# Fused two-layer decoder, float32, one core: the low parts of the expert up weights taken by GpSimd, the gate's and experts' loads issued first, the first rounding column in two halves

### What is the reference?

```python
x = _layernorm(x + _L0_attn_ref(...))      # gated scan
x = _layernorm(x + _L0_xattn_ref(...))     # long convolution
x = _layernorm(x + _L0_ffn_ref(...))       # selected low-rank update
x = _layernorm(x + _L1_attn_ref(...))      # causal attention
x = _layernorm(x + _L1_xattn_ref(...))     # self and cross attention with fp8 linears
x = _layernorm(x + _L1_ffn_ref(...))       # experts

def _div_clamp_fp8(x, scale):
    y = jnp.clip(x.astype(jnp.float32) / scale, -FP8_MAX, FP8_MAX)
    y = y.astype(jnp.bfloat16).astype(jnp.float32)
    return _fp8_roundtrip(y)

def _L1_ffn_ref(hidden_states, w_gate, w1, w3, w2):
    x = hidden_states.reshape(-1, H)
    logits = SOFTCAP * jnp.tanh((x @ w_gate) / SOFTCAP)
    probs = jax.nn.softmax(logits, axis=-1)
    _, idx = jax.lax.top_k(probs, TOPK)
    mask = jax.nn.one_hot(idx, E, dtype=probs.dtype).sum(-2)
    weights = probs * mask
    out = jnp.zeros_like(x)
    for e in range(E):
        h = jax.nn.silu(x @ w1[e]) * (x @ w3[e])
        out = out + h @ w2[e] * weights[:, e:e + 1]
    return out.reshape(orig_shape)
```

### Which lines change?

Four things are edited. (1) The rests of pieces 1, 2, 4 and 5 are computed by GpSimd before its first gather; VectorE keeps piece 6, after `owners`; TensorE and ScalarE keep 0, 3 and 7. (2) TensorE waits for the rests ahead of the first up product instead of ahead of the first transpose of gathered rows. (3) In the gate layer SyncE issues the gate's and the experts' loads before the two stores of the last rows. (4) In `round_codes` ScalarE scales the first column in two halves, VectorE takes each half of it through all three steps before the next, and TensorE runs three float32 products of the identity first.

```diff
@@ -47,7 +47,8 @@
 PIECE = 2
 UP_PIECES = 2 * E // PIECE
 ROWS = 32
-WARM_UNITS, WARM_PRODUCTS, WARM_AT_END, BY_PE = 4, (3, 4), 15, (0, 2, 3, 7)
+WARM_UNITS, WARM_PRODUCTS, WARM_AT_END = 4, (3, 4), 15
+BY_PE, BY_POOL, BY_DVE = (0, 3, 7), (1, 2, 4, 5), (6,)
 WHOLE = 1.5 * 2.0 ** 23
 
 
@@ -1467,6 +1468,7 @@
     TILES = TOK // W512
     BY_ACT = TILES // 2
     HALF = TOK // 2
+    halves = [slice(h * HALF, (h + 1) * HALF) for h in range(2)]
     y = sbuf(ctx, "y0", [P, 3, TOK], BF16)
     p2 = sbuf(ctx, "p20", [P, 2, TOK], BF16)
     m = sbuf(ctx, "m0", [P, 2, TOK], BF16)
@@ -1493,6 +1495,8 @@
 
         @block.tensor
         def _(pe):
+            for _ in range(3):
+                pe.matmul(ps[7][:, 0:2 * P], ident[:, :], ident[:, :].unsqueeze(1).to_broadcast([P, 2, P]), start=True, stop=True)
             pe.wait_ge(s_signs, 4)
             for n in range(N):
                 for q in range(TILES):
@@ -1511,8 +1515,9 @@
             def scaled(n):
                 if n >= 3:
                     act.wait_ge(s_z, (n - 2) * TILES)
-                act.activation(y[:, n % 3, :], XT[:, n % CB, :], ACT.Copy,
-                               scale=quant.inv[:, n // CB, n % CB:n % CB + 1]).then_inc(s_y, 1)
+                for h in (halves if n == 0 else [slice(0, TOK)]):
+                    act.activation(y[:, n % 3, h], XT[:, n % CB, h], ACT.Copy,
+                                   scale=quant.inv[:, n // CB, n % CB:n % CB + 1]).then_inc(s_y, 1)
 
             scaled(0)
             scaled(1)
@@ -1526,22 +1531,35 @@
 
         @block.vector
         def _(dve):
-            halves = [slice(h * HALF, (h + 1) * HALF) for h in range(2)]
-
-            def round_up(n):
-                dve.wait_ge(s_y, n + 1)
-                for h in halves:
-                    dve.tensor_scalar(y[:, n % 3, h], y[:, n % 3, h], FP8_MAX, -FP8_MAX, ALU.min, ALU.max).then_inc(s_clamp, 1)
-                for i, h in enumerate(halves):
-                    dve.wait_ge(s_clamp, 2 * n + i + 1)
-                    dve.tensor_scalar(p2[:, n % 2, h].bitcast(U16), y[:, n % 3, h].bitcast(U16), 0x7F80, None,
-                                      ALU.bitwise_and).then_inc(s_power, 1)
+            def clamp(n, i):
+                dve.wait_ge(s_y, n + 2 if n else i + 1)
+                h = halves[i]
+                dve.tensor_scalar(y[:, n % 3, h], y[:, n % 3, h], FP8_MAX, -FP8_MAX, ALU.min, ALU.max).then_inc(s_clamp, 1)
+
+            def power(n, i):
+                dve.wait_ge(s_clamp, 2 * n + i + 1)
+                h = halves[i]
+                dve.tensor_scalar(p2[:, n % 2, h].bitcast(U16), y[:, n % 3, h].bitcast(U16), 0x7F80, None,
+                                  ALU.bitwise_and).then_inc(s_power, 1)
+
+            def magic(n, i):
                 if n >= 2:
                     dve.wait_ge(s_z, (n - 1) * TILES)
-                for i, h in enumerate(halves):
-                    dve.wait_ge(s_power, 2 * n + i + 1)
-                    dve.tensor_scalar(m[:, n % 2, h], p2[:, n % 2, h], FP8_MIN_NORMAL, ROUND, ALU.max, ALU.mult
-                                      ).then_inc(s_magic, 1)
+                dve.wait_ge(s_power, 2 * n + i + 1)
+                h = halves[i]
+                dve.tensor_scalar(m[:, n % 2, h], p2[:, n % 2, h], FP8_MIN_NORMAL, ROUND, ALU.max, ALU.mult
+                                  ).then_inc(s_magic, 1)
+
+            def round_up(n):
+                if n == 0:
+                    for i in range(2):
+                        clamp(n, i)
+                        power(n, i)
+                        magic(n, i)
+                    return
+                for step in (clamp, power, magic):
+                    for i in range(2):
+                        step(n, i)
 
             def copied(n):
                 for q in range(BY_ACT, TILES):
@@ -2072,10 +2090,10 @@
         act.wait_ge(self.up_loaded[q], 16)
         act.activation(self.high[:, i, e, :], self.low[:, i, e, :].bitcast(F32), ACT.Copy).then_inc(self.s_hi, 1)
 
-    def split_low(self, dve, q):
+    def split_low(self, eng, q):
         i, e = self.place(q)
-        dve.wait_ge(self.s_hi, q + 1)
-        dve.tensor_tensor(self.low[:, i, e, :], self.low[:, i, e, :].bitcast(F32),
+        eng.wait_ge(self.s_hi, q + 1)
+        eng.tensor_tensor(self.low[:, i, e, :], self.low[:, i, e, :].bitcast(F32),
                           self.high[:, i, e, :].bitcast(F32), ALU.subtract).then_inc(self.s_lo, 1)
 
 
@@ -2096,10 +2114,10 @@
         with nc.Block() as block:
             @block.sync
             def _(sp):
+                sp.dma_start(gate[:, :, 0:E], io["w_gate"].rearrange("(k p) n -> p k n", p=P)).then_inc(d_gate, 16)
+                experts.load_up(sp, io, range(0, UP_PIECES // 2))
                 for name in ("rows_x", "sums"):
                     sp.dma_start(io[name][(B - 1) * S:B * S, :], X[:, B - 1, :]).then_inc(experts.stored, 16)
-                sp.dma_start(gate[:, :, 0:E], io["w_gate"].rearrange("(k p) n -> p k n", p=P)).then_inc(d_gate, 16)
-                experts.load_up(sp, io, range(0, UP_PIECES // 2))
 
             @block.gpsimd
             def _(pool):
@@ -2290,7 +2308,6 @@
                 choice = mask[:, :, :].rearrange("p b e -> p (b e)")
                 pe.matmul(ps[6][:, 0:B * E], tri[:, :], choice, start=True, stop=True)
                 pe.matmul(ps[6][:, B * E:2 * B * E], ones[:, :], choice, start=True, stop=True).then_inc(s_cnt, 1)
-                subtract(2)
                 subtract(3)
                 for c in range(2 * B // CHUNK):
                     pe.wait_ge(s_pairs, 2 * c + 2)
@@ -2300,8 +2317,6 @@
                     mm.then_inc(s_map, 1)
                 subtract(7)
                 pe.wait_ge(s_own, 1)
-                pe.wait_ge(experts.s_lo, UP_PIECES - len(BY_PE))
-                pe.wait_ge(s_left, len(BY_PE) * PIECE * CB)
                 pe.wait_ge(s_ids, 2)
                 loaded = [pe.alloc_register(f"expert{i}") for i in range(PER + 1)]
                 expert = {}
@@ -2324,6 +2339,9 @@
 
                 def up(u):
                     pe.wait_ge(s_xe, u.n + 1)
+                    if u.peeled and u.n == 0:
+                        pe.wait_ge(experts.s_lo, len(BY_POOL) + len(BY_DVE))
+                        pe.wait_ge(s_left, len(BY_PE) * PIECE * CB)
                     if u.before(2):
                         pe.wait_ge(s_mu, u.n - 1)
                     at = bass.ds(expert[(u.g + UP) % PER + 1], 1)
@@ -2386,11 +2404,10 @@
 
                 experts.split_high(act, 1)
                 keep(0)
-                experts.split_high(act, 2)
-                experts.split_high(act, 3)
-                keep(2)
+                for q in range(2, 5):
+                    experts.split_high(act, q)
                 keep(3)
-                for q in range(4, UP_PIECES):
+                for q in range(5, UP_PIECES):
                     experts.split_high(act, q)
                 keep(7)
 
@@ -2434,6 +2451,8 @@
 
                 pool.affine_select(out=tri[:, :], in_=tri[:, :], compare_op=ALU.is_ge, fill=0.0,
                                    base=-1, pattern=[[1, P]], channel_multiplier=-1).then_inc(s_cst, 1)
+                for q in BY_POOL:
+                    experts.split_low(pool, q)
                 pool.wait_ge(s_ids, 2)
                 pool.wait_ge(experts.stored, experts.STORES)
 
@@ -2543,7 +2562,6 @@
                     dve.tensor_tensor(values[c % 2][:, :, 0:NT], at_tile[c % 2][:, :, :], spread(token, NT), ALU.mult)
                     dve.tensor_tensor(values[c % 2][:, :, NT:2 * NT], at_tile[c % 2][:, :, :], spread(best, NT), ALU.mult
                                       ).then_inc(s_pairs, 1)
-                experts.split_low(dve, 1)
                 dve.wait_ge(s_map, 2 * B // CHUNK)
                 dve.tensor_scalar(ids[:, :], bH[:, 0:NT], empty[:, 0:1], None, ALU.add).then_inc(s_ids, 1)
                 dve.tensor_copy(weight[:, :], bH[:, NT:2 * NT]).then_inc(s_ids, 1)
@@ -2551,9 +2569,8 @@
                                        end[:, :].unsqueeze(1).to_broadcast([P, NT + 1, E]), ALU.is_gt))
                 link(dve.tensor_reduce(owner[:, :], past[:, :, :], AX.X, ALU.add))
                 dve.tensor_scalar(owners[:, :], owner[:, :], float(E - 1), None, ALU.min).then_inc(s_own, 1)
-                experts.split_low(dve, 4)
-                experts.split_low(dve, 5)
-                experts.split_low(dve, 6)
+                for q in BY_DVE:
+                    experts.split_low(dve, q)
                 dve.wait_ge(s_ids, 2)
 
                 def low_x(u):
```

### What does the profiler show before the change?

One profiled execution on the slowest core, in us unless ns is written; L12 is line 12 of the kernel. 1 busy time (PEld: TensorE's weight loads), 2 busy tenths in 40 slices (PEclk: granted clock), 3 DMA queues, 4 the chain that ended last, 5 costly groups with the idle time before them and its releaser, 6 DMA issues. The chain is left out here.

```text
span 1421.6 us, 28335 instructions
## 1 busy us (share of the span) xinstructions
PE 1319.8 (93%) x8469; PEld 1096.3 (77%) x8469; DVE 1077.4 (76%) x2576; ACT 944.5 (66%) x3180; POOL 904.3 (64%) x1093
## 2 busy tenths in 40 slices
PE   9998888895799999999999999999999977999992
PEld 4445566663499999999999999899998855889881
DVE  5898758896788888888998888888888847444443
ACT  3997547775578887888887777777777846332331
POOL 4996237774177687786887766766767832455542
PEclk9999889998999999999999999999999999999996
DMA  9321110000101002002020020010100258576764
GB/s 342 154 119 59 36 46 2 2 2 1 60 2 63 28 1 98 2 31 71 23 79 33 1 90 2 24 67 2 46 1 27 71 174 300 134 170 159 165 160 133
DMA packets 55160, 105.83 MB, mean 74 GB/s; under 512 B 5053, under 2 KB 33669, under 8 KB 52709
## 3 DMA queue, kind: packets, MB, share of 16 engines
q1 hardware_dynamic: 46100, 84.90, 17.4%
q0 software_dynamic: 7488, 10.23, 4.5%
q10 hardware_dynamic: 1424, 8.91, 1.5%
HBM read 75.58 MB, written 28.44 MB: 73 GB/s over the span
## 5 line engine op out<-in xcount | busy, mean ns | idle before, releaser
L1852 ACT ACTIVATE pr_<-ps,neg_ 128x128 f32<-128x128 f32 x512 | 181.3, 366 | 64.9 <-DVE neg_ L1987 64.9
L1869 ACT ACTIVATE y<-ps,invsm 128x128 bf16<-128x128 f32 x512 | 146.4, 369 | 61.5 <-PE ps L1767 61.3
L1922 POOL TENSOR_TENSOR rstd<-var,half 128x6 f32<-128x6 f32 x128 | 172.5, 1347 | 10.1 <-POOL var L1917 0.2
L1933 POOL TENSOR_TENSOR z<-t,m 128x512 fp32r<-128x512 f32 x128 | 148.9, 1163 | 3.3 <-DVE t L2013 3.3
L1917 POOL TENSOR_TENSOR var<-stat,deps 128x6 f32<-128x6 f32 x128 | 26.2, 205 | 182.6 <-DVE stat L1967 182.5
L1749 PEld LDWEIGHTS ps<-qkt 128*128 128x128 f32 x1024 | 134.0, 191 | 10.4 <-ACT qkt L1836 2.8
L1778 PE MATMUL ps<-phi,z 128*128 128x256 f32 x512 | 138.2, 303 | 1.2 <-POOL z L1933 1.2
L1749 PE MATMUL ps<-qkt 128*128 128x128 f32 x1024 | 135.3, 275 | 2.5 <-ACT qkt L1844 2.4
L1926 POOL TENSOR_TENSOR pr_<-pr_,rec_ 128x512 f32<-128x512 f32 x128 | 133.6, 1043 | 1.4 <-DVE rec_ L1994 1.4
L1767 PE MATMUL ps<-XT 128*128 128x256 f32 x512 | 131.8, 380 | 2.8 <-ACT XT L1860 2.8
L1778 PE MATMUL ps<-plo,z 128*128 128x256 f32 x512 | 127.2, 279 | 0.0
(11 more groups left out here) (352 smaller groups left out, 4035.0 us busy)
## 6 DMA issues: line engine op xcount, KB each, us to landing
f_w_low<-w_low SPq DMA_DIRECT2D x39, 512.0 KB, 3.7
centred<-raw_weights ACTq DMA_DIRECT2D x8, 1024.0 KB, 3.9
w_low<-w_dram SPq DMA_DIRECT2D x8, 1024.0 KB, 10.6
aw_st<-centred SPq DMA_DIRECT2D x7, 1024.0 KB, 6.0
raw_weights<-wself_dram SPq DMA_DIRECT2D x4, 1024.0 KB, 13.8
raw_weights<-wcross_dram SPq DMA_DIRECT2D x4, 1024.0 KB, 15.1
w_rest<-w_dram SPq DMA_DIRECT2D x8, 512.0 KB, 3.9
w_high<-w_top SPq DMA_DIRECT2D x8, 512.0 KB, 2.7
```

Of the source, the lines that this page charges most:

```text
L1852: ins = act.activation(pr[:, u.par, h, :], bS[:, h * S:(h + 1) * S], ACT.Exp, bias=neg[:, u.par, h:h + 1], accum_out=tot[:, u.par, h:h + 1])
L1869: ins = act.activation(y[:, u.par, h * S:(h + 1) * S], bO[:, h * S:(h + 1) * S], ACT.Copy, scale=invsm[:, head:head + 1])
L1922: pool.tensor_tensor(rstd[:, u.par, 0:6], v, half[:, :], ALU.pow).then_inc(s_rstd, 1)
L1933: pool.tensor_tensor(z[:, u.par, :], t[:, u.par, :], m[:, u.par, :], ALU.subtract).then_inc(s_z, 1)
```

### What were the times without the change?

| | us |
|---|---|
| time, median of 3 (lowest to highest) | 1427.23 (1423.76 to 1427.83) |
| the profiled execution's own time | 1423.34 |
| its span | 1421.6 |
| TensorE busy | 1319.8 (93%) |
| VectorE busy | 1077.4 (76%) |
| ScalarE busy | 944.5 (66%) |
| GpSimd busy | 904.3 (64%) |
| mean granted TensorE clock | 0.977 of full |

### What was expected?

The start of the expert loop was taken to set the end. First transpose 4.9 us earlier plus 1.6 us in the rounding made 6.5 us; allowing for run spread, 1420.3 us was forecast, range 1415.5 to 1424.5.

### Did it help?

The kernel now needs 1.1% more time.

The changed kernel takes 1442.31 us (median; 1439.83 to 1442.80) against 1426.41 us before (1423.76 to 1427.83): ratio 1.0109, 95% interval 1.0094 to 1.0124. It is 15.9 us slower.

The account below looks back on a forecast made before the run.

Parts of the forecast that it names:

- The step that failed: Before the first gather: GpSimd takes about 5 us a piece, 20 for four, from about 1170.6 to near 1191.
- the strongest way to the other side: Routing: GpSimd and VectorE delay each other, 10 us a piece on GpSimd, about 1438 us; chance of slower 0.05.
- Row lists 2 us earlier: End of routing: row lists and TensorE's last rest come 2 us earlier, gather issued at about 1192.3 instead of 1194.46.
- the 2.28 us of piece 1: Between routing and row lists: VectorE's subtraction of piece 1 goes away, taking out 2.28 us.
- Gather landed by 1196.5, first transpose 4.9 us earlier: Start of the expert loop: gathered rows there by 1196.5, first transpose then instead of at 1201.38, gaining 4.9 us.
- 1.6 us in the rounding: In `round_codes`: TensorE's first products, for which VectorE waited 1.84 us, start some 1.8 us earlier; 1.6 us counted.
- 1 us in the gate layer: End of the gate layer: the load ScalarE's first split waited 4.15 us for is issued some 1 us earlier.
- That the loop behind runs at a fixed pace: Expert loop: tiles behind its start keep a fixed pace, so the kernel gains what the first up product gains.

### Why was the prediction wrong?

The forecast was 1420.3 us (1415.5 to 1424.5), faster by 6 us; measured were 1442.31 us, slower by 15.9 us.

**The step that failed** is that GpSimd needs about 20 us for four pieces, can start at about 1170.6 and is done near 1191, just before its first gather. It counted GpSimd's time and took it to be free for everybody else. The cost of a piece was right (4.5 to 4.7 us measured against 5). But a VectorE operation that reads two tensors from SBUF, and starts while GpSimd subtracts one of these pieces, stands still until that subtraction ends, and the routing is a serial chain of just such operations. Four of them, of 0.29 or 0.48 us, showed 4.31, 4.49, 4.46 and 4.80 us: 16.7 us. That is the main cause. With the subtractions left out and all else as changed the kernel took 1420.64 us, 4.9 us under the kernel before in the same series of runs; with the pieces back on VectorE and TensorE 1421.76 us, 5.7 us under it; with the GpSimd part put alone into the kernel before 1447.59 us, 20.2 us over it. GpSimd itself was done at 1200.31, not at 1191: its fourth piece waited 11.28 us for ScalarE's high part, and ScalarE 10.12 us for TensorE's products, which stood behind the held routing. The prediction named such a collision as the strongest way to the other side, but turned round: GpSimd would be slowed to 10 us a piece. It was VectorE that waited, and a chance of 0.05 was far too low. The 20 us were worked out from a GpSimd subtraction of 1.27 us in the attention. That row could not show the collision: the VectorE operations beside it read one operand from PSUM and kept their usual time (0.48 and 0.68 us).

What decides is the form of the operation. With GpSimd only filling with zeros, operations with two SBUF inputs kept their 0.29 us, while casts and TENSOR_SCALARs from SBUF to SBUF, usually 0.17 us, took up to 1.83 us, the length of a fill; only a TENSOR_SCALAR of 128 x 1 kept its 0.15 us. With the subtractions cut in four, single waits fell to the length of a quarter, yet the kernel took 1440.25 us: the chain waited more often. The Trainium skill, page "SBUF — State Buffer", section "Who interferes with whom", says that GpSimd shares a pair of ports with VectorE, held exclusively for a whole instruction: a VectorE instruction with two SBUF inputs contends with a GpSimd one that reads SBUF, a copy, cast or `tensor_scalar` in a two-port mode with any, and `tensor_reduce` with none. The traces agree on all three: 4.31 us, 1.83 us, and 0.29 us for a reduction inside a subtraction. The whole instruction is borne out by subtractions and fills, but not by every GpSimd instruction with two SBUF inputs: beside a power of 128 x 6 that took 1.35 us a VectorE sum of two SBUF tensors kept its 0.69 us (rows in the last section).

**The second loss follows from the first.** TensorE sat idle 12.79 us for the mask and 4.76 us within the map; from 1201.6 to 1212.1 its granted clock was 0.50 of full, 1.2 GHz, and 48 map products took 0.22 us each. VectorE waited 5.74 us for the last, against 2.10 us with the subtractions left out: 3.6 us. With 17.2 us on VectorE's chain (40.2 against 23.0: the 16.7 us, and 0.5 us more of waiting for TensorE's counts at its lower clock) that is the 20.9 us by which the row lists came later than in that kernel (46.0 against 25.1 from the routing's start). The later wait held no saving to set against it. With filler products to keep TensorE busy there the kernel took 1443.61 us: they brought the last 48 products to 0.11 us, but cost as much as they gave, so the 3.6 us are read from traces, not shown by a run.

**Row lists 2 us earlier** would have held without the collision, but by luck. Its terms were 1 us from the earlier loads and the 2.28 us of piece 1, taken from in front of the lists; of these 3.3 us it took 2 and gave no reason. The gate layer gave 2.0 us, and piece 1 only 0.3 us with the subtractions left out, since VectorE then waited 2.10 us for TensorE's map.

**Gather landed by 1196.5, first transpose 4.9 us earlier** failed as well, and would have cost most of that term without any collision. The first gather did land about in time: the first transpose started 4.7 us after its issue with the pieces put back, against 4.2 assumed. But the loop transposes the second tile before the first up product, and the second gather landed about 7 us after its issue (1193.31 to 1200.4 with the pieces put back), while the first loads of down weights were under way. From row lists to first up product it is 9.9 us before, 9.8 after, 10.4 with the pieces put back. The end of VectorE's subtractions, which the prediction took for the limit, hid this second one.

**1.6 us in the rounding** was right in size: 31.6 us became 29.7. Its reason, that TensorE's first products start 1.8 us earlier, holds in part. They started about 1.3 us earlier (first weight load 2.7 against 3.9 us after the layer's first operation). The rest goes with TensorE's clock: behind the three products of the identity its granted clock rose from 0.50 to full 4.8 us after the layer's start instead of 8.2, and a product took 0.38 instead of 0.63 us from there. **1 us in the gate layer** was too small: 10.7 us became 8.7. **That the loop behind runs at a fixed pace** held: 218.5 and 217.6 us. With the GpSimd part taken out these gains are what remains, 1421.76 us, ratio to the kernel before 0.9968 (0.9955 to 0.9980).

### What carries over to other kernels?

Before giving work to an idle GpSimd, look at what VectorE does in the same stretch: if it is a serial chain of short SBUF-to-SBUF operations, one long GpSimd instruction can hold each for its whole length, and cutting it in pieces hardly helps. Overlap it with operations that read PSUM, or with reductions. And when one wait ends a stall, ask what the next one would be (here a gather that landed at almost the same moment) before booking the whole of it as gain.

### What did the runs show of the hardware?

- GpSimd instructions block VectorE by form: subtractions (two reads) hold two-input operations, SCALAR_TENSOR_TENSOR (1.25 us), scans, casts and TENSOR_SCALARs; fills hold casts and TENSOR_SCALARs (1.83 us) only. Not held were a read of PSUM with one input (the copy of the counts kept 0.29 us while GpSimd filled, and while it subtracted in quarters) and a TENSOR_SCALAR of 128 x 1 (0.15 us in both).
- A long GpSimd instruction does not hold by its length alone. In the attention of the kernel before, GpSimd raises 128 x 6 values to a power in 1.35 us, and inside it VectorE adds two tensors from SBUF in its 0.69 us (the mean of 92 such sums is 692 ns). Why this one leaves VectorE free was not tested.

```profile
1046.97 1.35 POOL L1922 TENSOR_TENSOR rstd<-var,half 128x6 f32<-128x6 f32 x1
...
1047.17 0.69 DVE L2013 TENSOR_TENSOR t<-y,m 128x512 f32<-128x512 bf16 x1
```

- A 128 x 2048 float32 subtraction took 4.54 us on GpSimd against 2.28 us on VectorE. The Trainium skill, page "GPSIMD Engine Reference", section "3.1 Elementwise — side-by-side cycle accounting", has 4497 ns and 2293 ns for an add of that size; the traces agree.
- The gather issued second landed after 6.5 to 7.1 us, where the median of all 39 before was 2.9 us; in each of these kernels three loads of 512 KB were issued around it. That the loads delay it was not tested.
